# Score and mask matmuls of two query tiles issued in groups, softmax emitted per pair

**Profiler page.** How to read it: one execution, slowest core, us unless ns; L and a number is a source line. 1 busy time by engine, 2 the same in 40 slices (tenths; PEclk the granted TensorE clock), 3 DMA queues, 4 the chain that set the end, 5 groups by cost and what they waited for, 6 DMA issues and landing times.

```text
span 4066.0 us, 41676 instructions; the slowest of 8 cores (3998.0 to 4066.0 us)
## 1 busy us (share of the span) xinstructions
PE 3335.1 (82%) x16208; PEld 1540.6 (38%) x16208; DVE 1187.8 (29%) x1421; ACT 813.9 (20%) x1175; POOL 154.8 (4%) x208
## 2 busy tenths in 40 slices
PE   2578888888889871666599999999999959957986
PEld 1334444444444430322244444444444424423332
DVE  3433333442342342655621111100111011112323
ACT  1223223332332330122211111111111210021000
POOL 0000000000000000000000000000000000000000
PEclk9777799999999985887899999999999979988998
DMA  5221030021012005334321111111111132225565
GB/s 166 83 64 28 30 88 27 9 80 44 21 50 67 29 10 203 135 130 135 130 57 37 42 42 37 42 30 28 42 42 34 47 110 108 97 79 198 209 234 184
DMA packets 174800, 328.00 MB, mean 81 GB/s; under 512 B 9104, under 2 KB 131344, under 8 KB 154128
## 3 DMA queue, kind: packets, MB, share of 16 engines
q1 hardware_dynamic: 138128, 162.26, 12.9%
q0 software_dynamic: 23232, 115.36, 8.9%
q10 hardware_dynamic: 13248, 47.72, 3.3%
HBM read 243.38 MB, written 81.92 MB: 80 GB/s over the span
## 4 chain that ended last, share of the span: by engine, by line
PE 69%; DMA 13%; DVE 9%; issue 7%; ACT 2%; DVEq 0%; ACTq 0%; SPq 0%; POOL 0%; POOLq 0%
PE ps L870 15%; PE ps L888 15%; PE ps L388 12%; PE ps L947 9%; PE ps L347 6%; DMA ys<-SM 4%; PE ps L603 3%; DVE SM L592 3%; PE ps L518 3%; PE ps L527 3%; PE ps L579 2%; PE ps L696 2%; DMA recs<-RCS 2%; DMA CF<-ys 2%; DMA CF<-wdT 1%
## 5 line engine op out<-in xcount | busy, mean ns | idle before, releaser
L870 PE MATMUL ps<-AT,BB 128*128 128x512 bf16 x2816 | 616.6, 380 | 5.7 <-DVE BB L846 5.7
L888 PE MATMUL ps<-AT,BB 128*128 128x512 bf16 x2816 | 615.0, 379 | 0.0
L947 PE MATMUL ps<-BB,AT 128*128 128x512 bf16 x2048 | 467.0, 391 | 145.3 <-DVE SM L823 104.1
L388 PE MATMUL ps<-AT,BB 128*128 128x512 bf16 x2048 | 495.6, 399 | 2.5 <-ACT BB L398 2.5
L542 DVE TENSOR_REDUCE STT<-ps 128x1 f32<-128x1024 f32 (+1 forms) x256 | 268.0, 1086 | 668.1 <-PE ps L527 627.7
L870 PEld LDWEIGHTS ps<-AT,BB 128*128 128x128 bf16 x2816 | 276.3, 98 | 338.7 <-issue 8.1
L888 PEld LDWEIGHTS ps<-AT,BB 128*128 128x128 bf16 x2816 | 275.1, 98 | 332.7
L947 PEld LDWEIGHTS ps<-BB,AT 128*128 128x128 bf16 x2048 | 204.2, 100 | 405.1 <-issue 177.9
L696 PE MATMUL ps<-BB,SM 128*128 128x512 bf16 x1024 | 257.4, 418 | 117.8 <-ACT SM L715 105.1
L903 DVE TENSOR_TENSOR SM<-SM 128x2048 bf16<-128x2048 bf16 x44 | 53.9, 1225 | 978.9 <-ACT SM L898 978.9
L388 PEld LDWEIGHTS ps<-AT,BB 128*128 128x128 bf16 x2048 | 209.0, 102 | 274.2 <-issue 97.8
(11 more groups left out here) (92 smaller groups left out, 1838.6 us busy)
## 6 DMA issues: line engine op xcount, KB each, us to landing
AT<-zTs SPq DMA_DIRECT2D x32, 1408.0 KB, 8.8
CF<-wqkvT SPq DMA_DIRECT2D x36, 1024.0 KB, 8.7
CF<-x POOLq DMA_DIRECT2D x32, 1024.0 KB, 7.4
zTs<-SM POOLq DMA_DIRECT2D x44, 512.0 KB, 4.8
CF<-woutT SPq DMA_DIRECT2D x16, 1024.0 KB, 6.1
CF<-recs ACTq DMA_DIRECT2D x16, 1024.0 KB, 4.6
x1s<-SM POOLq DMA_DIRECT2D x16, 1024.0 KB, 5.0
ys<-SM POOLq DMA_DIRECT2D x32, 512.0 KB, 5.3
```

The costliest lines, as they stand in the source:

```text
L388: ins = e.matmul(ps1[:, _nn * 512:(_nn + 1) * 512], _w[:, k * P:(k + 1) * P], h1T(k, _h2 * 1024 + _nn * 512, 512), start=(k == 0), stop=(k ...
L870: ins = e.matmul(ps0[:, n * 512:(n + 1) * 512], BB[:, (_base + k // 4) * 2048 + (k % 4) * 512 + _htl * P: (_base + k // 4) * 2048 + (k % 4 ...
L888: ins = e.matmul(ps1[:, n * 512:(n + 1) * 512], BB[:, (_base + k // 4) * 2048 + (k % 4) * 512 + _htl * P: (_base + k // 4) * 2048 + (k % 4 ...
L947: ins = e.matmul(_pso[:, n * 512:(n + 1) * 512], _zz[:, kt * P:(kt + 1) * P], wd_ap(kt)[:, n * 512:(n + 1) * 512], start=(kt == 0), stop=( ...
```

**Starting point.**

| what | value |
|---|---|
| median of 3 runs | 4027.11 us (4025.47 to 4095.45) |
| profiled execution, its own time | 4067.55 us |
| its span on the slowest core | 4066.0 us |
| PE busy | 3335.1 us (82%) |
| DVE busy | 1187.8 us (29%) |
| ACT busy | 813.9 us (20%) |
| PE share of the chain that ended last | 69% |
| scores, line 518: busy, mean of one matmul | 178.9 us, 399 ns |
| mask, line 527: busy, mean of one matmul | 179.4 us, 400 ns |
| row maximum on VectorE, line 542: busy | 268.0 us |
| exponential on ScalarE, line 549: busy | 257.9 us |

**Task.**

```python
def _layernorm(x, axis=-1, eps=1e-5):
    m = jnp.mean(x, axis=axis, keepdims=True)
    v = jnp.var(x, axis=axis, keepdims=True)
    return (x - m) / jnp.sqrt(v + eps)

# attention, per batch element and head (16 heads of 128, window C = 512)
    kc = two_chunks(k)            # previous chunk and own chunk: 1024 keys
    vc = two_chunks(v)
    scores = jnp.einsum('bhnid,bhnjd->bhnij', qc, kc) * scale
    band = (j >= i) & (j <= i + C)
    mask = band[None] & (kv_global >= 0)
    scores = jnp.where(mask[None, None], scores, jnp.finfo(scores.dtype).min)
    probs = jax.nn.softmax(scores, axis=-1)
    out = jnp.einsum('bhnij,bhnjd->bhnid', probs, vc)

# feed-forward: weights are (wq - 128) * scale
    gate = jax.nn.silu(_qlinear(x, wq_gate, s_gate))
    up = _qlinear(x, wq_up, s_up)
    return _qlinear(gate * up, wq_down, s_down)

# the layer, x is (8, 2048, 2048)
    x = x + _layernorm(attention(_layernorm(x), w_qkv, w_out))
    x = x + _layernorm(ffn(_layernorm(x), ...))
```

**Modification.** The mask matmuls of a tile no longer follow its score matmuls. The score matmuls of two tiles are issued, then the mask matmuls of both in one group that marks all four banks as written, and then the row maxima and exponentials of the two tiles are emitted. The arithmetic and the number of instructions stay as they were.

```diff
--- before.py
+++ after.py
@@ -504,40 +504,13 @@
                 probsT_pg = [smp[4 + 2 * cpar], smp[5 + 2 * cpar]]
                 probsT_ap = SMpg(4 + 2 * cpar, 2)
 
-                for t in range(4):
-                    sq0 = chn * C + t * P
+                def softmax_chain(t):
                     reg = (t % 2) * 1024
                     sc_bks = [bank[2 * (t % 2)], bank[2 * (t % 2) + 1]]
-
-                    def smm(e, _t=t, _sq0=sq0, _chn=chn, _par=par,
-                            _nsk=nsk, _ksk0=ksk0, _reg=reg):
-                        scp = ps0[:, _reg:_reg + _nsk]
-                        mkap = (mask_tile(_t)[:, 512:1024] if _chn == 0
-                                else mask_tile(_t))
-                        for half in range(_nsk // 512):
-                            e.matmul(
-                                scp[:, half * 512:(half + 1) * 512],
-                                BB[:, (12 + 2 * _par) * 2048 + _sq0:
-                                   (12 + 2 * _par) * 2048 + _sq0 + P],
-                                BB[:, (13 + 2 * _par) * 2048 + _ksk0
-                                   + half * 512:
-                                   (13 + 2 * _par) * 2048 + _ksk0
-                                   + half * 512 + 512],
-                                start=True, stop=False)
-                            ins = e.matmul(
-                                scp[:, half * 512:(half + 1) * 512],
-                                IDB[:],
-                                mkap[:, half * 512:(half + 1) * 512],
-                                start=False, stop=True)
-                        return ins
-                    tr.emit("PE", smm,
-                            reads=[qT_pg, kT_pg, rMK, rIDB], writes=sc_bks)
-
                     nbr = st_res(f"nb{par}_{cpar}_{t}")
                     a_nb = stcol_of(f"nb{par}_{cpar}_{t}")
                     den_ap = DEN[:, h * 16 + chn * 4 + t:
                                  h * 16 + chn * 4 + t + 1]
-
                     tr.emit("DV", lambda e, _nsk=nsk, _a=a_nb, _reg=reg:
                             e.reduce_max(_a, ps0[:, _reg:_reg + _nsk],
                                          axis=AX.X, negate=True),
@@ -551,6 +524,48 @@
                                          accum_out=_dn),
                             reads=sc_bks + [nbr],
                             writes=[rDEN, probs_pg[pgi]])
+
+                for t in range(4):
+                    sq0 = chn * C + t * P
+                    reg = (t % 2) * 1024
+                    sc_bks = [bank[2 * (t % 2)], bank[2 * (t % 2) + 1]]
+
+                    def smm(e, _t=t, _sq0=sq0, _chn=chn, _par=par,
+                            _nsk=nsk, _ksk0=ksk0, _reg=reg):
+                        scp = ps0[:, _reg:_reg + _nsk]
+                        for half in range(_nsk // 512):
+                            ins = e.matmul(
+                                scp[:, half * 512:(half + 1) * 512],
+                                BB[:, (12 + 2 * _par) * 2048 + _sq0:
+                                   (12 + 2 * _par) * 2048 + _sq0 + P],
+                                BB[:, (13 + 2 * _par) * 2048 + _ksk0
+                                   + half * 512:
+                                   (13 + 2 * _par) * 2048 + _ksk0
+                                   + half * 512 + 512],
+                                start=True, stop=False)
+                        return ins
+                    tr.emit("PE", smm,
+                            reads=[qT_pg, kT_pg, rIDB], writes=sc_bks)
+
+                    if t % 2 == 1:
+                        def mkm(e, _t=t, _chn=chn, _nsk=nsk):
+                            for tt in (_t - 1, _t):
+                                _reg2 = (tt % 2) * 1024
+                                scp = ps0[:, _reg2:_reg2 + _nsk]
+                                mkap = (mask_tile(tt)[:, 512:1024]
+                                        if _chn == 0 else mask_tile(tt))
+                                for half in range(_nsk // 512):
+                                    ins = e.matmul(
+                                        scp[:, half * 512:(half + 1) * 512],
+                                        IDB[:],
+                                        mkap[:, half * 512:
+                                             (half + 1) * 512],
+                                        start=False, stop=True)
+                            return ins
+                        tr.emit("PE", mkm, reads=[rMK, rIDB],
+                                writes=bank[0:4])
+                        softmax_chain(t - 1)
+                        softmax_chain(t)
                     if t == 1:
                         drain_fill(1)
```

**Outcome.** Change in run time: +3.9%.

The changed kernel takes 4190.58 us (median of 9 runs, 4182.73 to 4504.19) against 4031.44 us (10 runs of the kernel before, 4025.47 to 4105.91). The ratio is 1.0388, 95% interval 1.0374 to 1.0402: 3.9% slower.

A forecast was written before the change was run, and what follows sets the result against it. The prediction took TensorE as attention's limit, stopping once per chunk for VectorE. Its terms, 41 + 16 + 3 = 60 us of loss with nothing given back later, led to 4087 us, eight times in ten between 4050 and 4112.

The forecast's parts named there:

- 60 us for later maxima: Attention: row maxima, copies and TensorE's return 41 us, second exponential 16 us, last and first heads 3 us; 60 us in all.
- TensorE stops once per chunk for VectorE's copies: Attention: transposes need a PSUM bank copied out after the maxima of tiles 2 and 3; TensorE idles 1.52 us.
- the maxima and the return slip by 0.86 us: Chunks with a predecessor: first tile complete only after both tiles' masks; 0.86 us, 48 times, 41 us.
- the fourth tile must wait for the second exponential: Attention, put down to the first pair: tile 3's scores wanted before that exponential ends; 0.33 us, 48 times, 16 us.
- The last head, with no projection matmuls to cover the waits, and the slower first heads: Attention: no projections cover the last head's new wait, and first heads run at a lower clock; estimated 3 us.
- No matmul is added or saved: Attention: the matmul count stays; only when the first tile of a pair is complete moves; no cost of its own.
- idle time costs what it lasts: Attention: waits priced at their own length, 41 and 16 us; lower clock only within the estimated 3 us.
- The rival of closer matmuls in a row on one weight tile: Attention: 0.02 us less for each of 896 score and mask matmuls, waits covered, 4010 us; no separate chance given.

**Why the prediction was wrong: the mechanism held, two costs were missing.**

The prediction was 4087 us, 60 us of loss, at most 4112. The kernel took 4190.58 us, and its ratio of 1.0388 is 156 us on the 4031.44 us of the kernel before. The main cause of the measured outcome is the grouping of the second pair of tiles: it makes VectorE's row maxima, its copies of the transposed probabilities and with them TensorE later in every chunk that still has transposes of its predecessor to do. That is 76 us of the stage's 157 when it is added to a kernel that has only the first pair grouped (1458.9 to 1534.5 us; the second kernel also spends 24 us more at the half clock, an estimated 9 of the 76).

On top come two costs for which the prediction had no term. One is a wait of TensorE for itself before each group of masks, the own-engine wait: 42 us. The other is time at its lower clock level, 1.2 instead of 2.4 GHz, called the half clock here: 35 us. And the term that it had, 60 us for later maxima, measured 80. Together these are the 97 us between the 60 forecast and the 157 of the stage.

The ends of the attention stage (medians of the cores that can be compared) give the parts. "Filler" are useless matmuls, put where TensorE stands idle for the maxima and copies:

| kernel | attention end, us | at half clock, us |
|---|---|---|
| before | 1474.6 | 88.7 |
| before, with 4 filler matmuls per chunk | 1454.9 | 41.0 |
| the same, tiles 0 and 1 grouped, no own-engine wait | 1458.9 | 47.8 |
| changed, 7 filler matmuls per chunk, no own-engine wait | 1534.5 | 71.7 |
| changed, 7 filler matmuls per chunk | 1576.2 | 75.1 |
| changed, no own-engine wait | 1598.0 | 262.8 |
| changed | 1631.3 | 225.3 |

Half clock: the fillers gained 1631.3 - 1576.2 = 55 us in the changed kernel and 1474.6 - 1454.9 = 20 us in the one before, so 35 us are the change's. Own-engine wait: 1576.2 - 1534.5 = 42 us. Later maxima and exponentials: 1534.5 - 1454.9 = 80 us. Taken in this order the three add up to the 157 us of the stage by construction. The timeline gives a price of its own: a chunk's stretch from tile 2's scores to TensorE's return grew from 4.30 to 5.94 us, which is 48 x 1.64 = 79 us for wait, masks and maxima of the second pair, and the own-engine wait at the 80 mask groups not in that stretch (all 64 first pairs and the 16 second pairs of half-width chunks) adds 80 x 0.31 = 25 us. That leaves about 53 us for the clock and the last head. The last head, from its first row maximum to the end of attention, grew from 50.2 to 67.9 us, some 11 us more than its share of the 79 and 25. So about 42 us are left for the clock elsewhere; 137 us more at the half clock, at the 0.37 us per us that the fillers won back, are an estimated 51, a part of them in the last head.

Point by point:

- **That TensorE stops once per chunk for VectorE's copies, and that a delay of them is lost time: right.** Its waits for the copies grew from 155.9 to 195.1 us, and no later stage gave anything back (from the end of attention on the changed kernel took 2546.5 us, the one before 2539.6).
- **That the maxima and the return slip by 0.86 us, 48 times, 41 us: right.** Of the 1.64 us by which the first maximum comes later, 0.86 us remain when the two waits of 0.47 and 0.31 us are taken off, and that is the pace of four matmuls. The product with 48 is the prediction's own, not a measurement.
- **That the fourth tile must wait for the second exponential, "about 0.33 us of new wait, 48 times, 16 us": the mechanism right, the size short.** In the chunk that was read in the timeline of the changed kernel it costs 0.47 us: 0.31 us of idle time are marked, but the two scores before would have let the next start 0.16 us earlier than the idle mark begins, because a matmul's record lasts 0.38 us where starts come 0.215 us apart. At 0.47 us it is 23 us. It was also put down to the first pair. With tiles 0 and 1 alone grouped the kernel lost only 4 us in attention: this wait needs the second pair's masks to be moved away.
- **That the last head, with no projection matmuls to cover the waits, and the slower first heads add an estimated 3 us: too small.** With fillers in both kernels and no own-engine wait the last head grew from 49.9 to 60.2 us. Of these 10 us, 4 are the delays of 0.86 + 0.47 us in its last three chunks, which the 48 already count, and 3 are the first pair's. In the changed kernel itself it grew by 18 us. The lower clock of the first heads, 0.81 from 272 to 600 us, was that of the slowest core of the profile before; core 0 was granted 0.96 to 0.97 there.
- **That the later maxima and exponentials cost 60 us in all: short by 20.** Measured 80 us with fillers in both kernels. Of these 41 + 23 = 64 us are the two parts of the second pair, 4 us the first pair and 3 us what else the last head lost. The 9 us left are about what 31 us more at the half clock (71.7 against 41.0 us) would cost at 0.37 us each, an estimated 11.
- **"No matmul is added or saved": true, and where the prediction stopped looking.** What was added is a boundary between two groups on one engine. The masks write the banks that the scores wrote, in a group of their own, and so wait for TensorE's own semaphore. The mask group starts 0.53 us after the last score matmul, not 0.215. Taking the wait away saved 33 us of attention, and 42 us with the fillers in; adding it alone to the kernel before cost 32 us, ratio 1.0083 (1.0063 to 1.0103). This step failed: the sum had no term for it. No other engine is behind it, so in the trace it hides as "issue" idle time of the weight loads, 81.2 us at the masks. The Trainium skill, "TensorE: Matmul & The Clock Gate", section "The mechanism" of its Part 3, says that matmuls start and end strictly in program order. The rows agree as far as they go: in the kernel before masks run on the scores' banks 0.215 us after them with no wait between.
- **That idle time costs what it lasts: wrong, and the second step that failed.** The prediction used the lower clock only within the 3 us for the last and first heads. But TensorE falls to its half level behind its stops: after 3.22 us idle, the weight loads came 0.43 us apart and 16 matmuls took 4.43 us instead of 3.62; after three stops of 2.38, 0.19 and 1.12 us close together they came 0.42 us apart. The attention stage had 225.3 us at 1.2 GHz, and 88.7 before. With seven useless matmuls in each stop, 72 us of work, it had 75.1 us, and attention ended 55 us earlier; in the kernel before, four of them brought the half clock from 88.7 to 41.0 us and the end of attention forward by 20 us. The changed kernel's share beyond what the kernel before also pays is 35 us. The same page of the Trainium skill, section "HAM oscillation — how this bites in real kernels", describes such falls and prices them at half of the throttled time. The direction agrees; the size here is 55 / 150 = 0.37 and 20 / 48 = 0.41 us gained per us of half clock removed. TensorE was idle in a tenth of its time at the half clock (12% in the changed kernel, 10% before, core 0), which explains a part of the difference; the rest is not explained by any run.
- **The rival of closer matmuls in a row on one weight tile, 4010 us: not seen.** Scores and masks start 0.215 us apart in either order, apart from the waits.

What stays open: how much of the 80 us is half clock. The fillers differ in number (4 and 7), no run removed the half clock entirely, and none grouped the second pair alone, so the 76 us hold on top of the first pair.

**What to carry to other kernels.**

When a change splits a run of matmuls into two groups, look at what the synchronization helper puts at the seam: a write after a write on the same engine became a wait of 0.31 us, 128 times, that no matmul count shows. When an engine's partner works on results in pairs, hand over the first result before starting the second; delaying it by four matmuls, 0.86 us, cost their whole time in the chunk that was read. And price a longer TensorE stop twice, for itself and for the half clock after it, or fill it with work.

**What was not expected of the hardware.**

Useless matmuls made both kernels faster: the one before by 0.7% (ratio 0.9928, 0.9907 to 0.9949) with 192 of them, the changed one by 55 us of attention with 336. Taking the own-engine wait away raised the half clock from 225.3 to 262.8 us, so that a shorter program spent more time at 1.2 GHz. The stops before the matmuls of probabilities and V had grown with it, 112.8 us in total after 104.6, the longest 3.6 us after 3.2; that they are the reason was not tested.
